# The second products of two dense feed-forwards with tokens as columns, in rounded halves

**Profiler page.** One profiled execution on the slowest core, in us unless ns is written; L12 is line 12 of the kernel. 1 busy time (PEld: TensorE's weight loads), 2 busy tenths in 40 slices (PEclk: granted clock), 3 DMA queues, 4 the chain that ended last, 5 costly groups with the idle time before them and its releaser, 6 DMA issues. The chain is left out here.

```text
span 1124.0 us, 18839 instructions
## 1 busy us (share of the span) xinstructions
PE 938.6 (84%) x6904; PEld 758.9 (68%) x6904; DVE 582.0 (52%) x1660; ACT 514.0 (46%) x949; POOL 396.6 (35%) x372
## 2 busy tenths in 40 slices
PE   4888999999998999978888876799278876499992
PEld 3566799999986898964444436789145554488882
DVE  7876422112146533375566755454498775654543
ACT  1666634434437443432543533656245542355552
POOL 4445100010014100440003133647455547655552
PEclk9999999999998999996989986999679987599996
DMA  9999910000000000046426004655200001555543
GB/s 359 192 186 189 179 67 1 1 1 1 1 1 1 1 1 1 1 149 158 118 62 151 14 19 149 207 175 171 76 1 1 1 1 41 162 164 179 179 131 112
DMA packets 80802, 101.35 MB, mean 90 GB/s; under 512 B 6729, under 2 KB 62128, under 8 KB 80328
## 3 DMA queue, kind: packets, MB, share of 16 engines
q1 hardware_dynamic: 74568, 89.61, 32.7%
q0 software_dynamic: 4992, 8.45, 2.2%
q10 hardware_dynamic: 1152, 2.10, 0.5%
HBM read 62.41 MB, written 38.89 MB: 90 GB/s over the span
## 5 line engine op out<-in xcount | busy, mean ns | idle before, releaser
L2993 ACT ACTIVATE hT<-PS,par 128x512 f32<-128x512 f32 x200 | 136.4, 688 | 174.6 <-PE PS L2897 173.1
L3033 DVE SCALAR_TENSOR_TENSOR X<-PS,wts,X 128x128 f32<-128x128 f32 x272 | 76.5, 345 | 218.6 <-PE PS L2916 218.5
L2916 PEld LDWEIGHTS PS<-regA,hT 128*128 128x128 f32 x1024 | 119.1, 192 | 3.1 <-issue 0.5
L2916 PE MATMUL PS<-regA,hT 128*128 128x128 f32 x1024 | 119.5, 275 | 0.0
L1639 POOL TENSOR_TENSOR score<-score,mx 128x1232 f32<-128x1232 f32 x32 | 72.0, 2249 | 92.8 <-DVE mx L1510 92.8
L2615 PE MATMUL PS<-q_up,halves 128*112 128x256 f32 (+1 forms) x276 | 85.1, 308 | 10.8 <-DVE hT L2748 8.7
L2895 PE MATMUL PS<-x_up,w_halves 128*128 128x512 f32 x200 | 87.1, 435 | 0.2 <-ACT hT L2993 0.2
L2896 PE MATMUL PS<-x_low,w_halves 128*128 128x512 f32 x200 | 80.2, 401 | 0.0
L2897 PE MATMUL PS<-x_up,w_halves 128*128 128x512 f32 x200 | 79.7, 399 | 0.0
L2616 PE MATMUL PS<-q_up,halves 128*112 128x256 f32 (+1 forms) x276 | 79.1, 287 | 0.0
L2617 PE MATMUL PS<-q_up,halves 128*112 128x256 f32 (+1 forms) x276 | 79.0, 286 | 0.0
(11 more groups left out here) (367 smaller groups left out, 2085.0 us busy)
## 6 DMA issues: line engine op xcount, KB each, us to landing
regA<-L3f_w SPq DMA_DIRECT2D x23, 704.0 KB, 4.1
regB<-L2f_w SPq DMA_DIRECT2D x23, 578.0 KB, 4.0
L2f_sorted_x<-empty_row SPq DMA_DIRECT2D x8, 1161.0 KB, 20.9
L3f_sorted_x<-empty_row SPq DMA_DIRECT2D x8, 1161.0 KB, 19.5
regA<-L0f_w SPq DMA_DIRECT2D x4, 768.0 KB, 16.5
regA<-L2f_sorted_x SPq DMA_DIRECT2D x23, 129.0 KB, 3.7
regB<-L3f_sorted_x SPq DMA_DIRECT2D x23, 129.0 KB, 3.9
par<-params SPq DMA_DIRECT2D x1, 2637.0 KB, 13.2
```

The lines of the kernel that those rows point to most:

```text
L2916: last = nc.tensor.matmul(PS[:, 4 + n % 2, j * P:j * P + P], hT[0:rows, n % 2, k, j * P:j * P + P], w2[0:rows, e, k, :], start=k == 0, sto ...
L2993: nc.scalar.activation(hT[:, n % 2, k, :], PS[:, i % 4, :], c["act"], bias=pc(f"{tag}_b1")[:, col:col + 1]).then_inc(h_ready.sem, 1)
L3033: nc.vector.scalar_tensor_tensor(X[:, t, :], PS[:, 4 + n % 2, j * P:j * P + P], wts[:, t, e:e + 1], X[:, t, :], ALU.mult, ALU.add)\
```

**Old kernel.**

| what | before |
|---|---|
| time, median of 3 executions | 1123.64 us (1123.62 to 1131.42) |
| the profiled execution, its own time | 1125.76 us |
| its span in the profile | 1124.0 us |
| granted TensorE clock, mean | 0.918 of full |
| TensorE busy | 938.6 us, 84% |
| VectorE busy | 582.0 us, 52% |
| ScalarE busy | 514.0 us, 46% |
| GpSimd busy | 396.6 us, 35% |
| f32 matmuls of the second products, L2916, `regA` (layer 0) | x1024, 119.5 us |
| the same, `regB` (layer 1) | x576, 70.1 us |
| TensorE from 200 to 240 us, and from 390 to 440 us | busy throughout, clock 1.00 |

**Task.**

```python
# layer 0: D = 128, hidden 512, 8 experts, the best 2 of them weighted
h = jax.nn.gelu(jnp.einsum('td,edh->eth', xf, W1) + b1[:, None, :], approximate=False)
expert_out = jnp.einsum('eth,ehd->etd', h, W2) + b2[:, None, :]
out = jnp.einsum('etd,te->td', expert_out, weights)

# layer 1: hidden 256, 8 experts (the best 2) and a shared one of weight 1
sh = jax.nn.gelu(flat @ sw1 + sb1, approximate=False)
shared_out = (sh @ sw2 + sb2) / N_SHARED
h1 = jax.nn.gelu(jnp.einsum('td,edh->teh', flat, rw1) + rb1[None], approximate=False)
expert_out = jnp.einsum('teh,ehd->ted', h1, rw2) + rb2[None]
mixed = jnp.einsum('ted,te->td', expert_out, weights)
```

**Change tried.** In layer 0 the experts 1 to 6, in layer 1 the experts 1 to 7 are "turned": 24 and 28 steps. The first and the last expert of each keep the old form. In a turned step the second products have the weights as the stationary side and 512 tokens as columns, again as three `F32R` matmuls per chunk. For this

- GpSimd splits the second weights of each turned expert (`split_second`);
- the hidden values are rounded to `h_upper`: in layer 0 all four chunks by GpSimd, in layer 1 chunk 0 by GpSimd and chunk 1 by ScalarE; VectorE subtracts to get `h_lower`;
- the result has tokens as columns, so the token weights are needed as a row on every partition: they are stored to DRAM and loaded broadcast into `qb`, once for each turned expert and group;
- the sums over turned experts are kept apart, in `y_sums`. VectorE multiplies from PSUM and adds in layer 0. In layer 1 VectorE only multiplies, into one of two buffers, and GpSimd adds;
- after the last turned expert TensorE transposes the sums back (`turn_back`) and VectorE adds them to `X` (`add_sums`).

```diff
+TURNED = {"L0f": range(1, 7), "L1f": range(1, 8)}
...
+            def sync(sp):
...
+                sp.dma_start(gates_dram[0:n_e, :], qb[0:n_e, :]).then_inc(gates_stored.sem, 16)
...
+                for e in turned:
+                    for g in range(NG):
+                        if e > turned[0]:
+                            sp.wait_ge(y_used.sem, y_used.at(TG * (NG * (e - 1) + g + 1)))
+                        cols = slice(g * 512, g * 512 + 512)
+                        sp.dma_start(qb[:, cols], gates_dram[e:e + 1, cols].to_broadcast([P, 512])).then_inc(gates_loaded[g].sem, 16)
...
+                def output_turned(n):
+                    e, at = n // NG, turned_before(n)
+                    if n % NG == 0:
+                        pe.wait_ge(second_split.sem, second_split.at(e - turned[0] + 1))
+                    pe.wait_ge(y_used.sem, y_used.at(TG * (n - 1)))
+                    if on_others:
+                        pe.wait_ge(h_up_ready.sem, h_up_ready.at(at + 1))
+                        pe.wait_ge(h_up_scalar.sem, h_up_scalar.at(at + 1))
+                    else:
+                        pe.wait_ge(h_up_ready.sem, h_up_ready.at(chunks * (at + 1)))
+                    dst = PS[:, 4 + n % 2, :]
+                    for k in range(chunks):
+                        up = h_upper[:, n % 2, k, :]
+                        nc.tensor.matmul(dst, second_upper[:, e % 2, k, :], up, start=k == 0, stop=False)
+                        nc.tensor.matmul(dst, second_low[:, e, k, :], up, start=False, stop=False)
+                    pe.wait_ge(h_low_ready.sem, h_low_ready.at(chunks * (at + 1)))
+                    for k in range(chunks):
+                        last = nc.tensor.matmul(dst, second_upper[:, e % 2, k, :], h_lower[:, n % 2, k, :],
+                                                start=False, stop=k == chunks - 1)
+                    last.then_inc(y_psum.sem, 1)
+
+                def turn_back(g):
...
+                    for j in range(TG):
+                        t = TG * g + j
+                        last = nc.tensor.transpose(PS[:, 6 + g % 2, j * P:j * P + P], y_sums[:, t * P:t * P + P], ident)
+                    last.then_inc(sum_psum.sem, 1)
...
+                        if on_others and is_turned(n) and k:
+                            a.wait_ge(h_ready.sem, h_ready.at(i + 1))
+                            nc.scalar.activation(h_upper[:, n % 2, k, :], hT[:, n % 2, k, :], ACT.Copy).then_inc(h_up_scalar.sem, 1)
...
+                def lower_hidden(n):
+                    for k in range(chunks):
...
+                        h = hT[:, n % 2, k, :]
+                        nc.vector.tensor_tensor(h_lower[:, n % 2, k, :], h, h_upper[:, n % 2, k, :].bitcast(F32), ALU.subtract).then_inc(h_low_ready.sem, 1)
+
+                def sum_turned(n):
...
+                    weighted = weighted_y[:, n % 2, :]
+                    nc.vector.tensor_tensor(y_sums[:, cols] if first else weighted, PS[:, 4 + n % 2, :], qb[:, cols], ALU.mult).then_inc(y_used.sem, TG)
+                    if first or on_others:
+                        return
+                    v.wait_ge(y_used.sem, y_used.at(TG * (n + 1)))
+                    ins = nc.vector.tensor_tensor(y_sums[:, cols], y_sums[:, cols], weighted, ALU.add)
...
+                for n in range(steps):
...
+                    if is_turned(n + 1):
+                        lower_hidden(n + 1)
+                    if is_turned(n - 3) and n - 3 >= NG * turned[-1]:
+                        add_sums((n - 3) % NG)
+                    if is_turned(n):
+                        sum_turned(n)
...
+                def split_second(e):
...
+                    up = second_upper[:, e % 2, 0:chunks, :]
+                    nc.gpsimd.tensor_copy(up, w2[:, e, :, :]).then_inc(p_step, st.one())
+                    p.wait_ge(p_step, st.n)
+                    nc.gpsimd.tensor_tensor(second_low[:, e, 0:chunks, :], w2[:, e, :, :], up.bitcast(F32), ALU.subtract).then_inc(second_split.sem, 1)
+
+                def upper_hidden(n):
+                    if n >= 2:
+                        p.wait_ge(y_psum.sem, y_psum.at(n - 1))
+                    for k in range(1 if on_others else chunks):
+                        p.wait_ge(h_ready.sem, h_ready.at(chunks * n + k + 1))
+                        nc.gpsimd.tensor_copy(h_upper[:, n % 2, k, :], hT[:, n % 2, k, :]).then_inc(h_up_ready.sem, 1)
...
+                def sum_step(n):
...
+                    nc.gpsimd.tensor_tensor(sums, sums, weighted_y[:, n % 2, :], ALU.add).then_inc(sum_stepped.sem, 1)
+
+                for n in range(NG, steps):
+                    e = n // NG
+                    if is_turned(n):
+                        upper_hidden(n)
+                    if on_others and is_turned(n - 1):
+                        sum_step(n - 1)
+                    if n % NG == 1 and e + 1 < n_e:
+                        split_weights(p, st, e + 1)
+                        split_second(e + 1)
```

More of the change, by code:

```diff
@@ L93, with build @@
 }
+TURNED = {"L0f": range(1, 7), "L1f": range(1, 8)}
 PACK = {"L2f": 4 * P + 4 * D + 4 + D, "L3f": 2 * 4 * 112 + 4 * D}
-def build(nc, x_in, par_in, mask_in, w_in, out, sorted_rows_of, sorted_y, q_dram, keys_dram):
+def build(nc, x_in, par_in, mask_in, w_in, out, sorted_rows_of, sorted_y, q_dram, keys_dram, gates_dram):
     ctx = ExitStack()
@@ L147, in build @@
         par = sb("par", [P, NPAR])
+        second_upper = under("second_upper", [2 * 512])[0][:, :].rearrange("p (b c d) -> p b c d", b=2, d=D)
         score = sb("score", [P, 3, H, K])
+        h_lower = under("h_lower", [2 * 4 * 512])[0][:, :].rearrange("p (b k n) -> p b k n", b=2, k=4)
         hT = sb("hT", [P, 2, 4, 512])
@@ L152, in build @@
         q_stack_0, q_stack_2b = under("q_stack_a", [4 * 512, 3 * 512], skip=[2 * NT * ROW])
+        second_lower = under("second_lower", [4096], skip=[4096])[0][:, :].rearrange("p (e c d) -> p e c d", e=8, d=D)
         regA = sb("regA", [P, 8192])
@@ L163, in build @@
         q_stacks = [[tile[:, 512 * r:512 * r + 512] for _, tile in parts for r in range(tile.shape[1] // 512)] for parts in q_parts]
+        h_upper = under("h_upper", [2 * 4 * 512], skip=[4608])[0][:, :].rearrange("p (b k n) -> p b k n", b=2, k=4)
+        second_lower_1 = under("second_lower_1", [2304], skip=[2304])[0][:, :].rearrange("p (e c d) -> p e c d", e=9, d=D)
         regB = sb("regB", [P, 11264])
@@ L198, in build @@
         w_rec, w_first, w_second, w_att, w_sq, w_ln = (score_flat[:, 512 * i:512 * i + 512] for i in range(1, 7))
+        weighted_y = score_flat[:, H * K + 8 * NT * E:H * K + 8 * NT * E + 1024].rearrange("p (b n) -> p b n", b=2)
         maxima_of = score_flat[:, 7 * 512:7 * 512 + TG * H].rearrange("p (j h) -> p j h", j=TG)
@@ L312, in sync_program @@
                     sp.dma_start(w2[0:rows, e0:e1, :, :], w_in[f][1][:, e0:e1, :, :]).then_inc(w_loaded[f][i], 16)
+            for gates_sync in dense_syncs:
+                gates_sync(sp)
             for tiles_sync in sparse_sync:
@@ L848, in wide_stage @@
             stack_rows = [sem(f"stack_rows{n}", 16 * moves(n) * len(range(n, passes, 3))) for n in range(3)]
-            stack_ones = [sem(f"stack_ones{n}", 16) for n in range(3)]
+            stack_ones = sem("stack_ones", 48)
             stack_shift = sem("stack_shift", 16 * RG * passes)
-            keys_stored = sem("keys_stored", 32)
+            keys_stored = sem("scratch_stored", 32)
             q_stored = [[sem(f"q_stored{s}{n}", 64) for n in range(2)] for s in range(sets)]
@@ L967, in ones @@
                     sp.dma_start(key_stack(n)[96:96 + 2 * HR, :, :].bitcast(F32),
-                                 minus_head[0:2 * HR, :].bitcast(F32).unsqueeze(1).to_broadcast([2 * HR, RG, HR * K])).then_inc(stack_ones[n].sem, 16)
+                                 minus_head[0:2 * HR, :].bitcast(F32).unsqueeze(1).to_broadcast([2 * HR, RG, HR * K])).then_inc(stack_ones.sem, 16)
                 def shift_rows(i):
@@ L1030, in products @@
                         pe.wait_ge(stack_shift.sem, stack_shift.at(16 * RG * (i + 1)))
-                        pe.wait_ge(stack_ones[i % 3].sem, stack_ones[i % 3].at(16))
+                        pe.wait_ge(stack_ones.sem, stack_ones.at(48))
                         pe.wait_ge(*loaded_rows(i))
@@ L1987, in route_stage @@
                         vector_first=vector_first, scalar=scalar, scalar_b2=scalar_b2, pool_clear=pool_clear, w_ready=w_ready, x_first=x_first,
-                        logits=logits_psum)
+                        logits=logits_psum, wT_ready=wT_ready, b2_psum=b2_psum)
         def values(ap, engine, most, waiter, ready):
@@ L2489, in sparse_stage @@
             y_scattered = [sem(f"y_scattered{i}", 32 * per_pack[i]) for i in range(4)]
-            y_back_loaded = [sem(f"y_back_loaded{g}", 32) for g in range(NG)]
+            y_back_loaded = [sem(f"group_loaded{g}", 32) for g in range(NG)]
             second_scaled = sem("second_scaled", NG)
```

(138 more changed lines are left out.)

**Estimate beforehand.** TensorE was taken to bound both feed-forwards. Layer 0's -14 us, layer 1's -3 and +3 for turning back gave about -14 us: 1109 us, range 1094 to 1129.

**After the run.** Change in run time: +1.6%.

| what | before | after |
|---|---|---|
| time, median of 10 executions | 1125.67 us | 1144.25 us |
| ratio, 95% interval | 1 | 1.0162 [1.0134, 1.0189] |
| span in the profile | 1124.0 us | 1142.1 us |
| granted TensorE clock, mean | 0.918 | 0.910 |
| TensorE busy | 938.6 us | 924.7 us |

What follows compares the result with a forecast made beforehand.

Steps and rivals of the forecast that it cites:

- TensorE bounds both feed-forwards: Both layers' feed-forwards: TensorE busy throughout at full clock, others waiting; a turned layer 0 step needs 5.65 us, not 6.37.
- Layer 0 gives 14 us: Layer 0's 24 turned steps: 5.8 us each in place of 6.37, 14 us less in all.
- VectorE and GpSimd exclude each other: VectorE operations on two SBUF tensors against GpSimd work: layer 0 sum 6.9 us a step, 5.6 with ten overlaps of 0.13.
- Layer 1 costs 3.1 us a step by the same sum: Layer 1: two subtractions, cast, addition and splits sum to 3.7 us, less overlaps 3.1 against 3.18; 1 to 4 us less.
- The strongest way to the other side: Both layers: full-duration exclusion, 6.9 and 3.7 us a step, +13 and +14 us, about 1153 us; no chance of its own.
- Turning the sums back costs 3 or 4 us: After the turned experts: TensorE transposes sums back, eight times four transposes, about 4 us, entered as +3 in the total.

**Why the prediction was wrong.**

The prediction was 1109 us, a gain of 14 us, with the time between 1094 and 1129. It came out slower, 1144.25 us against 1125.67.

**The main cause.** In layer 1 the divided work closes a ring of waits between GpSimd and VectorE, each of which works through its instructions in the order of its program. VectorE subtracts for step n+1 before it multiplies step n, and the subtraction waits for GpSimd's rounding of step n+1; GpSimd adds the product of step n before it rounds step n+2. Rounding, two subtractions, product and addition follow one another, 3.85 us for each step, where TensorE needs 2.8; and once for each expert 2.3 us of weight splits stand in the ring as well. The 27 turned steps took 112.9 us in place of 90.5. In the same kernel the steps before GpSimd's first addition took 2.78 us. Moving GpSimd's addition one step later, with the same work on each engine, gave back 17 of the 32 us that layer 1 had lost (ratio to the kernel before 1.0014 in place of 1.0162).

**Point by point.**

- *TensorE bounds both feed-forwards, and a 512-column product in rounded halves costs it 0.234 us.* Right. A step of layer 0 fell from 6.37 to 5.59 us, where 5.65 was forecast.
- *Layer 0 gives 14 us, at 5.8 us a step.* Right, a little low: the step took 5.59 us, the trace has 15.5 us less between the layer's first and last second product, the transposes back included, and with layer 0 turned alone the kernel had a ratio of 0.9867, 15 us. (Five operations of 0.68, four of 0.61 and 0.95 of splits add up to 6.8 and not to 6.9 us; it changes nothing.)
- *VectorE and GpSimd exclude each other when VectorE reads two SBUF tensors, with some overlap at each hand-over.* Right for layer 0: subtraction and rounding grew from 0.68 and 0.61 to 0.96 and 0.90 us, and TensorE did not wait. The Trainium skill, "SBUF — State Buffer", section "Who interferes with whom", says that a VectorE instruction with two SBUF inputs contends with a GpSimd instruction that reads SBUF, and that one with at most one SBUF input, outside the 2-port modes, does not. The trace agrees: the multiplication from PSUM kept 0.678 us in the midst of it.
- *Layer 1 costs 3.1 us a step by the same sum, 1 to 4 us less in all.* This is the step that failed. It took the sum of the work that excludes itself, less an overlap at each hand-over, for the length of the step, as in layer 0, and left the order of the waits out. Such a sum can do for the length only where the waits run one way. In layer 0 GpSimd's rounding waits for ScalarE and TensorE, so VectorE trails behind it and work overlaps. In layer 1 GpSimd's addition waits for VectorE's product and stands ahead of the rounding that VectorE waits for. So VectorE's multiplication of 0.68 us, which the sum left out because it excludes nobody, is part of the step, and the overlaps of 0.6 us do not take place: 3.87 us and a share of 0.57 for the splits are 4.4, and 4.42 us is what the steps with an addition took; over all 27 the mean was 4.18. The exclusion took next to nothing there (612, 689 and 1288 ns for rounding, subtraction and addition are close to what they take alone).
- *The same sum with the ring opened.* Even then 3.1 us was too low: with the addition one step later the step took 3.50 us, as GpSimd's additions ran ahead of the subtractions and TensorE waited for the lower halves. With the addition cut to 32 columns it took 2.97.
- *The strongest way to the other side.* It had the two engines exclude each other for full durations, 6.9 us a step in layer 0 and 3.7 in layer 1, and 1153 us. The measured 1144.25 us lie nearer to it than to 1109, but by luck: layer 0 had no such loss, and layer 1's loss came without exclusion.
- *Turning the sums back costs 3 or 4 us.* Right for the transposes: a step that holds four of them took 3.62 us in place of 3.19, and there are eight. But the end of layer 1 takes 24.2 us in place of 12.7, about a third of what the layer lost, and the prediction had no term for what GpSimd's new work pushes back. 14.8 us of work for the next layer's keys, which used to run under layer 1's matmuls, now starts after GpSimd's last addition and stands before the norm that everything at the layer's end waits for. VectorE waits 7.76 us for the norm's `rstd` from GpSimd, and TensorE 9.07 us behind it. This cause is read from the trace; no run moved the work for the keys away.

The balance of layer 1: about +22 us in the turned steps, +11.5 at the end, -1 at the beginning, +32.3 in all. Layer 0 gave 15.5 us back.

**What to carry to other kernels.**

When work is divided between engines, write down each engine's order for two neighbouring steps and follow the waits once round: if a path comes back to the same instruction of the next step, a step cannot be shorter than the sum along it, however idle every engine is. Moving one instruction a step later in one engine's order was a repair that cost no work here. GpSimd was only 35% busy before, and was still the wrong place for an addition that stood ahead of a rounding for which the others waited. Look also at what stands behind the added work in the same queue: here a block for the next layer lost the cover under which it had run.

**What the runs showed of the hardware.**

- Opening the ring made single instructions slower while the kernel became faster: the subtraction went from 689 to 1250 ns on average, since the two engines now ran at the same time. In these traces undisturbed durations next to long idle times were the sign of the ring, stretched durations that of contention.
- In the rows of the kernel that adds one step later, whoever started first went first. Two subtractions that began 0.07 us after GpSimd's addition of 1.28 us took 2.78 us in place of 1.29. GpSimd's next rounding, which began at 436.00 us while they were held, took 1.07 us in place of 0.61, so it did not pass ahead of them undisturbed.
- TensorE's waits cost clock as well, a little. In the changed kernel TensorE waited 2.74 us up to 409.89 us; from 410 to 420 us the granted clock was 0.66, and a product for the next layer's keys took 1058 ns at the lower level (1.2 GHz) in place of 592. There GpSimd's rounding waited 0.93 us for the GELU behind TensorE's products, and the step took 4.83 us in place of 3.85. The ring's 3.85 us was read at a clock of 1.00.
